# A four-layer hybrid kernel on eight cores: value products of the second attention issued in pieces with six slots of exponentials, GpSimd additions in the last mixture for one lane, eight identity turns ahead of the last heads

## The chip, the cores and the metric

The kernel runs on the 8 NeuronCores of one Trainium2 chip. Each core works on two of the 16 sequences and exchanges nothing with the others. The time of a run is the device time, in microseconds, of the slowest core, from one launch. A core has TensorE (PE, matrix products and turns), VectorE (DVE), ScalarE (ACT), GpSimd (POOL) and SyncE (SP, which only issues transfers here). Each engine runs its own list of instructions in the written order; engines meet only at semaphores.

## The reference

Input x is 16 x 512 x 128 in fp32. Four layers follow each other, each with a layer norm in front and a residual around it:

```
x = x + attn_a(ln(x))      # 16 heads of 64, causal, returns ln(x) + out @ Wo
x = x + ffn(ln(x))         # mixture: 8 experts 128 -> 128, softmax gate, the best 2 kept
x = x + attn_b(ln(x))      # 16 heads of 8, scores * exp(-alpha*|i-j|), then softmax
x = x + ffn(ln(x))         # the same mixture again
```

In `attn_b` the decay multiplies the scores before the softmax, and no mask is applied. In `ffn` all eight expert outputs are computed and weighted by gates of which only two per token are not zero:

```
y   = einsum('bsi,eoi->bseo', x, We) + be
out = einsum('bseo,bse->bso', y, gate_sparse)
```

## The kernel before, in words

The two sequences of a core are its two lanes, l = 0 and 1. All five instruction lists are written by one planner, `run`, from a common grid of slots. A lane passes through the slots of the first attention (`unit_a`), the first mixture (`tail_a`), the head and the units of the second attention (`head_b`, `unit_b`) and the tail with the last mixture (`tail_b`). Lane 1 is `OFFSET` = 4 slots behind lane 0, and in every slot each engine gets lane 0's instructions and then lane 1's. While both lanes are in the units of the second attention, `both_b` writes the slot for both. Nothing is reordered later, so the order in the grid is the order on each engine.

**Second attention.** A unit is 128 queries of one head against all 512 keys. Each lane has 64 units. PE computes the scores (`scores_b`, L1355) into one of three banks that both lanes share in turn. DVE multiplies them by the decay and takes the row maximum (`step_b` of the vector block, L1008). POOL subtracts the maximum (L482). Three slots after the scores PE turns the unit (`turn_b`, L1370), which makes eight small transposes into a pair of banks, with two such pairs in alternation. ACT takes the exponential from there into `probs_t` (`exponentiate_turned`, L658), one slot later. One slot of exponentials holds one head's half of the queries, two units; there are `PT_SLOTS_B` = 5 of them per lane, used in rotation. Eight units, four heads for 256 queries, make a group; a lane has eight groups. `values_by_probs_b` (L1322) forms the value products of a whole group in one block: for each of the four key tiles j, four matmuls, one per head, side by side in four column tiles of the one shared bank. The profile lists each fp32 matmul as two records, so a block is 32 records. It stands in the slot where m % 8 is 1 (m is the slot less the lag of three), so the two lanes' blocks come every four slots in alternation. ACT copies the result to `raw_b` two slots later (`keep_group`, L645). After every second group `turn_quad` (L1330) turns the four heads back and DVE normalises them (`normalise_quad`, L987 and L990) before the other lane may write the shared bank.

The exponentials lie at the start of the tile `probs_t`, called arena there. Behind them stood the plain queries and keys (`qk_f`), whose place is later used for the turned heads (`heads_b_t`) and the raw heads (`raw_b`).

**Tail of a lane.** PE turns the finished heads (`turn_heads_b`, L1410). For lane 1 it first issues `HEAD_TURNS` = 16 turns of the identity matrix (`keep_clock`, L1190), whose result nobody reads, between a wait for the lane's last exponentials and the wait for its normalised heads. Then come the projection (L1417), the residual and statistics on DVE, the inverse deviation on POOL (L433), the normalised input (L815) and its turn (L1111, copied by ACT at L554).

**A mixture.** Every token tile i of four has two products, experts 0 to 3 and 4 to 7, each of three matmuls (L1103 to L1105). The first four products (tiles 0 and 1) are copied by ACT (L689) and mixed by DVE with 16 operations of the form product times gate plus sum (`mix`, L891). The other four (tiles 2 and 3) are scaled by ACT, expert by expert (`scale_product`, L698). PE then sums them with identity matmuls (`sum_scaled`, L1143), together with the bias of the experts, which is a matmul of the turned gates (L1141, or L1157 in `expert_biases`). The turned gates come from PE (`transpose_gates`, L1150) and are copied by ACT (`transposed_gates`, L705). `POOL_SUMS` says for which stage and lane tile 2 is summed by POOL instead (`sum_tile`, L455 three times and L459 once). In the kernel before it does so in the last mixture for both lanes. DVE adds everything together at the end (`finish_mix`, L904); in the last mixture SP then sends the result out.

Of the kernel before, what the change touches and what calls it, by code (L numbers as in the profile page):

```python
# [47 lines left out]
PT_SLOTS_B = 5  # L48
# [10 lines left out]
POOL_SUMS = [[False, False], [True, True]]  # L59
# [26 lines left out]
HEAD_TURNS = 16  # L86
GROUP_AT, KEEP_AT, TURN_AT, NORMALISE_AT = 1, 3, 4, 5
# [34 lines left out]
def hybrid_kernel(nc, x, wq_t, wk_t, wv, wo, bwq_t, bbq, bwk_t, bbk, bwv_t, bbv, bwo_t, bbo, alpha,  # L122
# [5 lines left out]
    with ctx:  # L128
# [81 lines left out]
        qk_f = [t[:, TB:TB + 2 * SEQ].rearrange("p (a q) -> p a q", a=2) for t in arena]  # L210
        heads_b_t, raw_b = [t[:, 0, :] for t in qk_f], [t[:, 1, :] for t in qk_f]
# [322 lines left out]
        def _(act):  # L534
# [172 lines left out]
            def mixture(l, stage, k):  # L707

                if k == NORM_AT[stage] + 4:
                    transposed_input(l, stage, 1)  # L710
                for n, at in enumerate(PRODUCT_AT[:MIXED_PRODUCTS]):
                    if k == GATE_AT[stage] + at + 1:
                        keep_product(l, stage, n)
                if k == GATE_AT[stage] + 2:
                    exponentials(l, stage)
                if 0 <= k - SCALE_AT[stage] < SCALED_PRODUCTS:
                    scale_product(l, stage, MIXED_PRODUCTS + k - SCALE_AT[stage])
                if k == SCALE_AT[stage] + 1:
                    transposed_gates(l, stage)
# [369 lines left out]
        def _(pe):  # L1089
# [218 lines left out]
            def values_by_probs_b(l, r):  # L1308

                pe.wait_ge(ptb_ready[l], GROUP * (r + 1))  # L1310
                g, half = r // 2, r % 2

                if r % 2 == l:
                    if l == 0 and r == 0:
                        pe.wait_ge(vb_ready[1], 1)
                    else:
                        pe.wait_ge(hb_ready[1 - l], (r + l) // 2)
                else:
                    pe.wait_ge(ob_ready[1 - l], r + l)
                for j in range(TILES):  # L1320
                    for hh in range(QUAD):
                        mm = nc.tensor.matmul(shared_bank[ROW * hh:ROW * hh + ROW, HALF * half:HALF * half + HALF], v_b[l][:, j, QUAD * g + hh:QUAD * g + hh + 2, :].rearrange("p h c -> p (h c)"),  # L1322
                                              probs_tb[l][:, (QUAD * r + HEAD_ORDER.index(hh)) % PT_SLOTS_B, j, :], start=(j == 0), stop=(j == TILES - 1))
                mm.then_inc(pvb_done[l], 1)
# [56 lines left out]
            def rest_b(l, n):  # L1381
                m = n - LAG[B]
                if 0 <= m < UNITS:
                    if m % GROUP == GROUP_AT and m > GROUP:
                        values_by_probs_b(l, m // GROUP - 1)
                    if m % (2 * GROUP) == TURN_AT and m > 2 * GROUP:
                        turn_quad(l, m // (2 * GROUP) - 1)

            def step_b(l, n):
                scores_b([(l, n)] if n < UNITS else [])  # L1390
                turn_lanes_b({l: n}, n + OFFSET * l)
                rest_b(l, n)

            def both_b(n):
                scores_b([(0, n[0])] if n[0] < UNITS else [])
                turn_lanes_b(dict(enumerate(n)), n[0])
                scores_b([(1, n[1])] if n[1] < UNITS else [])
                for l in LANES:
                    rest_b(l, n[l])
# [19 lines left out]
            def mixture(l, stage, k):  # L1419
# [10 lines left out]
                if k == SCALE_AT[stage] + 2:  # L1430
                    expert_biases(l, stage)
# [33 lines left out]
            def tail_b(l, k):  # L1465
                if k == 0:
                    values_by_probs_b(l, GROUPS - 1)
# [49 lines left out]
```

## Time and profile before

| | |
|---|---|
| median of 3 runs | 392.16 us (391.2 to 393.73) |
| the profiled execution | 392.2 us |
| span of its slowest core, from first to last instruction | 390.4 us |
| spans of the eight cores | 387.9 to 390.4 us |
| mean granted TensorE clock per core | 0.977 to 0.986 |
| PE busy, share of the span | 340.7 us, 87% |
| ACT busy | 259.6 us, 66% |
| DVE busy | 247.0 us, 63% |
| POOL busy | 182.7 us, 47% |

Times inside the profile are counted from the first instruction of the slowest core. The first attention runs to about 188 us, the first mixture to about 231, the units of the second attention from 243 to about 352, and the last mixture to 388. A record of the timeline gives start, length, engine, line, operation and tile names; a bracket gives the idle time of the engine before it and what released it. Matmul records overlap, since they are pipelined: their length is longer than the pitch from one to the next. The granted clock is given as a share of 2.4 GHz; 0.50 is 1.2 GHz.

### The profile page before, as it was taken

What the parts mean: (1) busy time and instruction counts of PE and PEld (TensorE: products, weight loads), DVE (VectorE), ACT (ScalarE), POOL (GpSimd) and SP (SyncE); (2) the same over time, 40 slices, a digit from 0 to 9 for tenths busy, and PEclk for the clock granted to TensorE, in tenths of its full rate; (3) what the DMA queues carried; (4) which work ended last, traced back from release to release, by engine and by line L of the source; (5) the groups of instructions that cost most, each with busy time, mean ns of one, the idle gap of its engine ahead of it and who ended that gap; (6) DMA issues with size and microseconds to landing.
All of it is one profiled execution on the core that took longest, in us unless ns stands there. A gap on an engine that the chain in (4) does not pass through costs nothing.

```text
span 390.4 us, 10701 instructions; the slowest of 8 cores (387.9 to 390.4 us)
## 1 busy us (share of the span) xinstructions
PE 340.7 (87%) x3708; PEld 251.1 (64%) x3708; DVE 247.0 (63%) x1001; ACT 259.6 (66%) x700; POOL 182.7 (47%) x293
## 2 busy tenths in 40 slices
PE   0587898899889998899899987899999999998993
PEld 0355665666557665665698875666667666766782
DVE  1676655554555455552047795887878878755797
ACT  1349898999999999996203931476767667572382
POOL 2515333433444444444411040898788878772133
PEclk9999899999999999998999999699999999999999
DMA  6830000000000000000000004615114000000001
GB/s 173 234 42 3 0 3 3 1 2 2 3 1 2 3 3 2 2 0 3 2 0 2 0 3 75 121 26 84 26 30 82 6 2 4 2 2 2 1 3 54
DMA packets 11365, 9.78 MB, mean 25 GB/s; under 512 B 2704, under 2 KB 8752, under 8 KB 11312
## 3 DMA queue, kind: packets, MB, share of 16 engines
q1 hardware_dynamic: 9680, 7.86, 10.0%
q10 hardware_dynamic: 1632, 1.25, 1.5%
q8 instruction: 30, 0.49, 0.5%
q14 instruction: 23, 0.19, 0.2%
HBM read 4.38 MB, written 0.52 MB: 13 GB/s over the span
## 4 chain that ended last, share of the span: by engine, by line
PE 65%; DVE 12%; issue 11%; ACT 5%; DMA 4%; POOL 2%; SPq 1%; DVEq 0%; ACTq 0%; POOLq 0%
PE R L1370 9%; PE O L1322 8%; PE O L1218 7%; PE R L1246 7%; PE R L1265 5%; PE O L1103 5%; PE R L1355 5%; PE O L1104 3%; DMA heads_a<-in 3%; PE O L1105 3%; DVE tokens L891 3%; PE R L1304 3%; PE O L1355 2%; ACT units L618 2%; DVE units L931 2%
## 5 line engine op out<-in xcount | busy, mean ns | idle before, releaser
L473 POOL TENSOR_SCALAR units<-units,inverse_sum 128x128 f32<-128x128 f32 (+3 forms) x128 | 66.4, 532 | 98.7 <-DVE inverse_sum L920 98.5
L482 POOL TENSOR_SCALAR units<-units,max_b 128x512 f32<-128x512 f32 x128 | 86.6, 694 | 29.4 <-DVE max_b L1008 29.2
L931 DVE CUSTOM_DVE_ANT_0 units<-R,causal 128x128 f32<-128x128 f32 (+3 forms) x128 | 57.9, 485 | 62.7 <-issue 30.0
L658 ACT ACTIVATE probs_t<-R 128x512 f32<-128x512 f32 x128 | 68.6, 614 | 41.2 <-PE R L1370 40.8
L618 ACT ACTIVATE units<-units,neg_max 128x128 f32<-128x128 f32 (+3 forms) x128 | 72.6, 574 | 5.5 <-DVE neg_max L931 5.5
L1008 DVE CUSTOM_DVE_ANT_0 units<-R,decay 128x512 f32<-128x512 f32 x86 | 56.5, 686 | 14.4 <-issue 11.6
L1370 PE MATMUL R<-ident,units 64*128 64x64 f32 x1024 | 56.2, 230 | 1.4 <-POOL units L482 0.8
L605 ACT ACTIVATE probs_t<-R 128x128 f32<-128x128 f32 (+3 forms) x128 | 49.4, 444 | 6.2 <-PE R L1265 5.9
L1370 PEld LDWEIGHTS R<-ident,units 64*128 64x128 f32 x1024 | 48.7, 142 | 5.5 <-issue 2.1
L1246 PE MATMUL R<-parts 64*128 64x384 f32 (+3 forms) x384 | 48.9, 349 | 0.6 <-ACT probs_t L605 0.5
L1265 PE MATMUL R<-ident,units 64*128 64x64 f32 x640 | 34.2, 229 | 14.0 <-DVE neg_max L931 10.2
L1265 PEld LDWEIGHTS R<-ident,units 64*128 64x128 f32 x640 | 28.9, 141 | 23.0 <-issue 15.0
L1355 PE MATMUL R<-parts 64*128 64x512 f32 x86 | 40.5, 503 | 2.6 <-DMA parts<-heads_a 0.7
L1218 PE MATMUL O<-probs_t,tokens 128*64 128x512 f32 (+3 forms) x256 | 39.3, 450 | 1.5 <-issue 1.5
L1246 PEld LDWEIGHTS R<-parts 64*128 64x128 f32 x384 | 31.2, 189 | 11.2 <-issue 7.5
L1008 DVE CUSTOM_DVE_ANT_0 units<-O,decay 128x512 f32<-128x512 f32 x42 | 28.8, 686 | 8.6 <-issue 8.6
L1322 PE MATMUL O<-probs_t,heads_a 128*32 128x256 f32 x512 | 31.0, 382 | 1.1 <-DVE tokens L990 1.1
L1218 PEld LDWEIGHTS O<-probs_t,tokens 128*64 128x64 f32 x256 | 18.1, 140 | 20.7 <-issue 17.0
L618 ACT ACTIVATION_READ_ACCUMULATOR units<-units,neg_max 128x1 f32 x128 | 27.0, 211 | 0.0
L433 POOL TENSOR_TENSOR rstd<-var_eps,minus_half 128x4 f32<-128x4 f32 x8 | 8.3, 1040 | 38.7 <-DVE var_eps L809 38.7
L1355 PEld LDWEIGHTS R<-parts 64*128 64x128 f32 x86 | 16.4, 198 | 12.3 <-DVE max_b L1008 7.4
L1322 PEld LDWEIGHTS O<-probs_t,heads_a 128*32 128x32 f32 x512 | 16.0, 109 | 12.1 <-issue 3.4
(146 smaller groups left out, 589.1 us busy)
## 6 DMA issues: line engine op xcount, KB each, us to landing
parts<-heads_a SPq DMA_DIRECT2D x58, 64.0 KB, 2.4
heads_a<-in SPq DMA_DIRECT2D x2, 512.0 KB, 10.8
tokens<-in SPq DMA_DIRECT2D x2, 256.0 KB, 6.0
probs_t<-in ACTq DMA_DIRECT2D x2, 256.0 KB, 6.8
probs_t<-in SPq DMA_DIRECT2D x2, 256.0 KB, 9.5
wo_sb<-in SPq DMA_DIRECT2D x1, 512.0 KB, 13.4
out<-tokens SPq DMA_DIRECT2D x4, 128.0 KB, 1.9
decay<-in SPq DMA_DIRECT2D x1, 448.0 KB, 6.8
```

Of the source, the lines that this page charges most:

```text
L473: nc.gpsimd.tensor_scalar(probs_a[l][:, m % P_SLOTS[A], 0:cols], probs_a[l][:, m % P_SLOTS[A], 0:cols], inverse_sum[l][:, m:m + 1], 1.0, A ...
L482: nc.gpsimd.tensor_scalar(logits_b[l][:, m % P_SLOTS[B], :], logits_b[l][:, m % P_SLOTS[B], :], -1.0, max_b[l][:, m:m + 1], ALU.mult, ALU. ...
L618: nc.scalar.activation(probs_a[l][:, e % P_SLOTS[A], 0:cols], probs_a[l][:, e % P_SLOTS[A], 0:cols], ACT.Exp, scale=-1.0, bias=neg_max[l][ ...
L658: nc.scalar.activation(probs_tb[l][:, t // 2 % PT_SLOTS_B, :, P * (i % 2):P * (i % 2) + P].rearrange("p j (a c) -> p a j c", a=2), turned_ ...
L931: nc.vector.tensor_tensor_reduce(out=probs_a[l][:, n % P_SLOTS[A], 0:cols], in0=scores_bank(l, n)[:, 0:cols], in1=causal[:, SEQ - cols:SEQ ...
L1008: nc.vector.tensor_tensor_reduce(out=logits_b[l][:, e % P_SLOTS[B], :], in0=single_bank(l, e), in1=decay[:, first:first + SEQ], scale=1.0, ...
L1218: mm = nc.tensor.matmul(O[l][DK * hh:DK * hh + DK, P * j:SEQ], v_a[l][:, j, DK * (h % V_HEADS):DK * (h % V_HEADS) + DK], probs_t[l][:, h % ...
L1246: mm = nc.tensor.matmul(scores_bank(l, n)[:, 0:cols], q[rows, slot, queries], k[rows, slot, 0:cols], start=(which == 0), stop=(which == 2))
L1265: mm = nc.tensor.transpose(to[:, half, HALF_P * j:HALF_P * j + HALF_P], of[rows, P * j:P * j + P], ident[rows, rows])
L1322: mm = nc.tensor.matmul(shared_bank[ROW * hh:ROW * hh + ROW, HALF * half:HALF * half + HALF], v_b[l][:, j, QUAD * g + hh:QUAD * g + hh + 2 ...
L1355: nc.tensor.matmul(single_bank(l, n), q_stack[l][rows, g, P * i:P * i + P], k_pad[l][rows, 2 * (g % 2) + hh // 2, :], start=True, stop=Tru ...
L1370: mm = nc.tensor.transpose(to[:, half, HALF_P * j:HALF_P * j + HALF_P], of[rows, P * j:P * j + P], ident[rows, rows])
```

## The change

Five edits, in the order of the diff:

- `PT_SLOTS_B` goes from 5 to 6. The sixth slot takes the place where `qk_f` stood, and `qk_f` (and with it the turned heads) now names the same sixth slot. `raw_b` moves to the last row of `heads_a`.
- `values_by_probs_b` gets an argument j and issues one quarter of a block. `GROUP_AT` = [1, 1, 1, 2] places the quarters: three in the slot of the block before, the fourth behind the scores and turns of the next slot. In the tail all four are issued together. The waits stand in front of the first quarter, the signal behind the last.
- `POOL_SUMS` of the last mixture is False for lane 1. POOL's four additions for that lane go. PE sums tile 2's two products with identity matmuls, as in the first mixture.
- `HEAD_TURNS` goes from 16 to 8.
- In the first mixture only, ACT copies the turned gates before it scales the first product, instead of after the second, and PE issues the biases one slot earlier. The last mixture keeps its order.

```
-PT_SLOTS_B = 5
+PT_SLOTS_B = 6
-POOL_SUMS = [[False, False], [True, True]]
+POOL_SUMS = [[False, False], [True, False]]
-HEAD_TURNS = 16
-GROUP_AT, KEEP_AT, TURN_AT, NORMALISE_AT = 1, 3, 4, 5
+HEAD_TURNS = 8
+GROUP_AT = [1, 1, 1, 2]
+KEEP_AT, TURN_AT, NORMALISE_AT = 3, 4, 5
...
-        qk_f = [t[:, TB:TB + 2 * SEQ].rearrange("p (a q) -> p a q", a=2) for t in arena]
-        heads_b_t, raw_b = [t[:, 0, :] for t in qk_f], [t[:, 1, :] for t in qk_f]
+        qk_f = [t[:, TB - 2 * SEQ:TB].rearrange("p (a q) -> p a q", a=2) for t in arena]
+        heads_b_t, raw_b = [t[:, 0, :] for t in qk_f], [t[:, 7, :] for t in heads_a]
...
+                if k == SCALE_AT[stage] and stage == A:
+                    transposed_gates(l, stage)
                 if 0 <= k - SCALE_AT[stage] < SCALED_PRODUCTS:
                     scale_product(l, stage, MIXED_PRODUCTS + k - SCALE_AT[stage])
-                if k == SCALE_AT[stage] + 1:
+                if k == SCALE_AT[stage] + 1 and stage == B:
                     transposed_gates(l, stage)
...
-            def values_by_probs_b(l, r):
-
-                pe.wait_ge(ptb_ready[l], GROUP * (r + 1))
+            def values_by_probs_b(l, r, j):
+
                 g, half = r // 2, r % 2
+                if j == 0:
+                    pe.wait_ge(ptb_ready[l], GROUP * (r + 1))
...
-                for j in range(TILES):
-                    for hh in range(QUAD):
...
-                mm.then_inc(pvb_done[l], 1)
+                for hh in range(QUAD):
...
+                if j == TILES - 1:
+                    mm.then_inc(pvb_done[l], 1)
...
+            def products_b(l, n):
+                m = n - LAG[B]
+                for j, at in enumerate(GROUP_AT):
+                    r, place = divmod(m - GROUP - at, GROUP)
+                    if place == 0 and 0 <= r < GROUPS - 1:
+                        values_by_probs_b(l, r, j)
...
-                if k == SCALE_AT[stage] + 2:
+                if k == SCALE_AT[stage] + 1 + stage:
                     expert_biases(l, stage)
...
                 if k == 0:
-                    values_by_probs_b(l, GROUPS - 1)
+                    for j in range(TILES):
+                        values_by_probs_b(l, GROUPS - 1, j)
```

## Rows read from the trace of the kernel before

**Rows 1.** By stretch: length, busy PE PEld DVE ACT POOL, clock; below, L1322.

```profile
290.76:297.10 6.34, 6.20 (x106) 4.27 (x105) 4.97 (x17) 4.41 (x10) 5.39 (x9) 1.00 0.45 77
...
L1322 PE MATMUL O<-probs_t,heads_a x512: 376/379/404, 257.8 to 357.1; 128*32 128x256 f32 x171
```

**Rows 2.** Waits of DVE and POOL, 251 to 345: total, times, longest.

```profile
DVE units L1008 <- issue: 17.3, 15, 1.7
...
POOL units L482 <- DVE max_b L1008: 15.9, 19, 1.5
```

**Rows 3.** The timeline around one block (start, length, engine, line, form, count).

```profile
290.76 1.93 PE L1322 MATMUL O<-probs_t,heads_a 128*32 128x256 f32 x32
...
292.63 0.49 PE L1355 MATMUL R<-parts 64*128 64x512 f32 x1
...
293.30 0.69 DVE L1008 CUSTOM_DVE_ANT_0 units<-R,decay 128x512 f32<-128x512 f32 x1 [1.37 <-issue]
293.31 0.47 PE L1355 MATMUL R<-parts 64*128 64x512 f32 x1
...
293.43 0.47 PE L1355 MATMUL O<-parts 64*128 64x512 f32 x1
...
293.95 0.69 DVE L1008 CUSTOM_DVE_ANT_0 units<-R,decay 128x512 f32<-128x512 f32 x1
```

**Rows 4.** The chain of waits just ahead of that block.

```profile
290.60 0.17 issue
```

**Rows 5.** The first mixture: timeline, and the gates' copy by line.

```profile
216.41 1.14 ACT L698 ACTIVATE heads_a<-R,gates 128x128 f32<-128x128 f32 x4
...
218.31 1.14 DVE L891 SCALAR_TENSOR_TENSOR tokens<-heads_a,gates,tokens 128x128 f32<-128x128 f32 x4
...
219.03 4.31 ACT L698 ACTIVATE heads_a<-R,gates 128x128 f32<-128x128 f32 x16
...
223.01 0.27 PE L1150 MATMUL O<-ident,gates 128*128 128x128 f32 x1
...
224.22 0.42 DVE L904 TENSOR_TENSOR tokens<-tokens,O 128x256 f32<-128x256 f32 x1 [1.91 <-PE O L1143]
...
231.05 0.42 DVE L904 TENSOR_TENSOR tokens<-tokens,O 128x256 f32<-128x256 f32 x1
...
L705 ACT ACTIVATE gates_t<-O 128x128 f32<-128x128 f32 x4 | 1.5, 364 | 0.0
```

**Rows 6.** The end of the last mixture, lane 1, timeline.

```profile
380.95 1.61 DVE L891 SCALAR_TENSOR_TENSOR tokens<-heads_a,gates,tokens 128x128 f32<-128x128 f32 x2
381.11 2.76 POOL L455 TENSOR_TENSOR heads_a<-heads_a 128x512 f32<-128x512 f32 x3 [0.76 <-ACT heads_a L698]
381.34 0.91 PE L1157 MATMUL O<-be_sb,gates_t 128*128 128x128 f32 x6 [0.26 <-ACT gates_t L705]
...
382.60 1.95 PE L1143 MATMUL O<-heads_a,ident 128*128 128x128 f32 x16
...
383.21 3.70 DVE L891 SCALAR_TENSOR_TENSOR tokens<-heads_a,gates,tokens 128x128 f32<-128x128 f32 x12
...
387.01 0.62 DVE L904 TENSOR_TENSOR tokens<-tokens,O 128x256 f32<-128x256 f32 x2
```

**Rows 7.** The last heads, timeline.

```profile
358.46 1.91 PE L1190 MATMUL R<-ident 128*128 128x128 f32 x16
...
359.35 1.28 DVE L815 TENSOR_SCALAR tokens<-resid,mean_var,rstd 128x128 f32<-128x128 f32 x4
...
361.34 0.59 ACT L554 ACTIVATE parts<-O 128x512 fp32r<-128x512 f32 x1
```

**Rows 8.** By stretch, as rows 1; the granted clock follows POOL's busy time.

```profile
244.00:250.00 6.00, 4.71 (x40) 3.17 (x39) 5.47 (x18) 1.79 (x3) 4.43 (x7) 0.70 0.72 132
250.00:256.00 6.00, 5.79 (x81) 4.92 (x81) 5.55 (x17) 4.32 (x9) 5.87 (x10) 0.73 0.59 98
...
364.10:371.10 7.00, 7.00 (x39) 5.71 (x39) 5.44 (x28) 3.10 (x6) 1.02 (x1) 1.00 0.01 4
```

More of the change, by code:

```diff
@@ L1306, in project_a @@
                 mm.then_inc(woa_done[l], 1)
[L1308 to L1310 removed]
+            def values_by_probs_b(l, r, j):
                 g, half = r // 2, r % 2
[L1313 to L1324 removed]
+                if j == 0:
+                    pe.wait_ge(ptb_ready[l], GROUP * (r + 1))
+                    if r % 2 == l:
+                        if l == 0 and r == 0:
+                            pe.wait_ge(vb_ready[1], 1)
+                        else:
+                            pe.wait_ge(hb_ready[1 - l], (r + l) // 2)
+                    else:
+                        pe.wait_ge(ob_ready[1 - l], r + l)
+                for hh in range(QUAD):
+                    mm = nc.tensor.matmul(shared_bank[ROW * hh:ROW * hh + ROW, HALF * half:HALF * half + HALF], v_b[l][:, j, QUAD * g + hh:QUAD * g + hh + 2, :].rearrange("p h c -> p (h c)"),
+                                          probs_tb[l][:, (QUAD * r + HEAD_ORDER.index(hh)) % PT_SLOTS_B, j, :], start=(j == 0), stop=(j == TILES - 1))
+                if j == TILES - 1:
+                    mm.then_inc(pvb_done[l], 1)
             def turn_quad(l, g):
@@ L1379, in turn_lanes_b, with quads_b @@
                         first = False
-            def rest_b(l, n):
+            def products_b(l, n):
                 m = n - LAG[B]
[L1383 to L1387, printed above, removed]
+                for j, at in enumerate(GROUP_AT):
+                    r, place = divmod(m - GROUP - at, GROUP)
+                    if place == 0 and 0 <= r < GROUPS - 1:
+                        values_by_probs_b(l, r, j)
+            def quads_b(l, n):
+                m = n - LAG[B]
+                if 0 <= m < UNITS and m % (2 * GROUP) == TURN_AT and m > 2 * GROUP:
+                    turn_quad(l, m // (2 * GROUP) - 1)
             def step_b(l, n):
@@ L1391, in step_b @@
                 turn_lanes_b({l: n}, n + OFFSET * l)
-                rest_b(l, n)
+                products_b(l, n)
+                quads_b(l, n)
             def both_b(n):
@@ L1398, in both_b @@
                 for l in LANES:
-                    rest_b(l, n[l])
+                    products_b(l, n[l])
+                    quads_b(l, n[l])
             def turn_heads_b(l):
```

## The prediction

> **What bounds the kernel now.** I began with the page: TensorE is the busiest engine and leads the chain that ended last. Its share of the span does not say what the second attention is worth, so I cut that stretch at the start of each block of value products. One block is 32 records of the line of `values_by_probs_b`, and the 512 records of that line make 16 blocks [rows 1]. Fourteen of them lie in the loop and the last of each lane lies in the tail, because the loop issues groups 0 to 6 of each of two lanes. A plain period from one block to the next is 6.34 us: PE 6.20 us busy, DVE 4.97, ACT 4.41, POOL 5.39 [rows 1]. PE looks full. The view of waits says otherwise: DVE stood idle 17.3 us in 15 waits and POOL 15.9 us in 19, both on work that comes from PE [rows 2]. A busy PE whose customers starve at one place in the period is not the bound everywhere.
>
> The timeline shows the place [rows 3]. A block starts at 290.76 and the next score at 292.63. DVE starts its next mask only at 293.30, after 1.37 us idle, that is 0.67 after that score. The other lane's score follows at 293.31 and is taken up at 293.95, again 0.64 later. The next slot's score is already there at 293.43, 0.80 after the first. So PE alone needs 0.80 us for a slot (two scores, 16 turns), while DVE needs 1.22 (two ops at a pitch of 0.61: 4.97 busy over 8 units and their accumulator reads). After the block PE soon runs ahead again and DVE sets the pace. The loop therefore alternates: PE bound through the block and the slot behind it, DVE bound for the other three slots. Ahead of the block stands 0.17 us in which PE waits for nothing that the profile shows [rows 4].
>
> **Part 1, products in pieces.** The work is the same 32 records. Three quarters stay, one quarter (j = 3) goes behind the next slot. The block's matmuls take 292.63 - 290.76 = 1.87 us [rows 3], so a quarter is 0.47. DVE's hole shrinks by 0.47. Against it stands the piece after the next slot. Count from the first score after the block: its mask runs 0.67 to 1.28, the second lane's 1.32 to 1.93. The third score now comes at 0.80 + 0.47 and, if the changeover of [rows 4] is paid again, 0.17 more: 1.44. With the 0.64 from score to DVE it is usable at 2.08, and the fourth at 1.44 + 0.68 + 0.64 = 2.76. The third mask ends at 2.69 and the fourth at 3.37. Four masks ended before at 0.67 + 4 x 0.61 plus two short gaps, about 3.16. The loss is 0.21 and the net 0.26 per block. If the changeover is only some 0.05 (the piece has none of the block's waits before it) the third score comes at 1.32, the loss is 0.10 and the net 0.37. I take 0.30, between the two: 14 x 0.30 = **-4.2 us**. The bounds are the whole quarter, 14 x 0.47 = -6.6, and the second rival below.
>
> The Trainium skill, page "TensorE: Matmul & The Clock Gate", section "The mechanism" of the part on row and column tiling, says that a weight load overlaps matmuls in flight only where the row groups differ. The products load full-height weights behind half-height turns, so by it every changeover is exposed: the sum would hold 14 x 0.26 = 3.6 and not 14 x 0.37 = 5.2. The trace has the 0.17 for a block with waits and nothing for a piece without.
>
> What covers the rest: the shorter period of about 6.05 still exceeds POOL's 5.39 and ACT's 4.41 [rows 1], and POOL is next, 0.6 us away. ACT's copy of a group stands two slots after the block, so the later last piece is done. Where a quad is turned, DVE's normalising precedes the next block, and it moves with DVE. The piece holds up, on PE, the next slot's scores and turns; that is the loss counted above.
>
> **Six slots of exponentials.** With five, the exponential of the eleventh unit would wait for the last piece; with six it waits two units later. No instruction is added. The keys' and queries' plain copy now lies in the sixth slot and the raw heads in `heads_a`; both were read long before these are written. Cost 0; without the sixth slot ACT would sit behind the piece, at most its 0.64 per block.
>
> **Part 2, lane 1's additions from GpSimd to PE.** Removed: four POOL ops (three adds within the product, one to the residual). What they cost is what DVE loses beside them. In the first mixture, where GpSimd adds nothing, four DVE mix ops take 1.14 [rows 5], a pitch of 0.266. In the last, two ops from 380.95 take 1.61 while POOL's adds run from 381.11, against 0.27 + 0.34 = 0.61: 1.0 lost. The twelve from 383.21 take 3.70 against 11 x 0.266 + 0.34 = 3.27: 0.43 lost [rows 6]. DVE would end 1.43 earlier. Lane 0's adds, and what they cost, stay. Added on PE: tile 2's two products are summed there (16 matmul records) and its bias is issued with the first, while one of three biases leaves the earlier group. At 0.112 us per record (16 records in 1.95 us, of which the last is 0.27 long, [rows 5, 6]), from 381.34: two biases 0.45, product 4 with its bias 1.11, product 5 0.89, product 6 1.11, product 7 0.89, the last starting late enough that ACT's scaling is done. That is 4.45, so PE's sums end at 385.8, visible at about 386.0. The final DVE adds started at 387.01 after DVE's own mixing [rows 6]; now they follow PE: **-1.0 us**. Ends: -1.4 (PE not late) and -0.3 (sums at a pitch of 0.15).
>
> **Part 3, eight turns instead of sixteen.** The 16 identity turns last from 358.46, 1.91 us with their latency; eight fewer save 0.9 on PE. But the next steps wait for others: DVE finishes lane 0's normalised input at 359.35 + 1.28 = 360.63. ACT's copy of that input started at 361.34, behind PE's turns and its own copy of the heads [rows 7]. It can start at 360.63 + about 0.4 = 361.04: **-0.3 us**, ends 0 and -0.7.
>
> **Part 4, gates copied first in the first mixture.** ACT's four scalings of lane 0 began at 216.41. The copy of the gates (0.36 us, [rows 5]) plus 0.15 for PE's turn now stands in front, so product 4 is kept 0.5 later, and PE's last product of lane 0 needs its bank. Of this about 0.3 reaches lane 0's final add, which DVE waited 1.91 us for at 224.22. For lane 1 ACT now waits in order for the gates' turn that PE issues at 223.01; before, it was scaling lane 1 from about 221.2, in the run of 16 from 219.03 [rows 5]. That loses ACT 2.1 us and delays PE's last product of lane 1 by 0.6, but lane 1's final add at 231.05 had DVE's own mixing in front of it, and PE's sums end about 1 us earlier. PE's biases only change places. **+0.3 us**, ends 0 and +0.8.
>
> Sum against the profiled execution's own 392.2 us (span 390.4 and 1.8 around it; the median of the runs is 392.16): 392.2 - 4.2 - 1.0 - 0.3 + 0.3 = **387.0 us**.
>
> **Rivals.**
> 1. The whole quarter is won: DVE never feels the piece, because the score behind it is still in time. For it: PE is 0.42 per slot faster than DVE. Against: the arithmetic above leaves 0.1 to 0.2 of hole. 392.2 - 6.6 - 1.0 = 384.6.
> 2. Slower: PE is the bound after all, 6.20 of 6.34 busy [rows 1], and the split only adds a changeover of 0.17 in 14 places. +2.4 - 1.0 = 393.6. It decides from the point where piece and changeover together put PE's path above DVE's in the slots behind too; against it stand DVE's waits [rows 2], which PE's full busy share would not remove.
> 3. A new wait eats most of it (DVE at the piece, ACT's order, a quad's normalising), 0.10 per block: 392.2 - 1.4 - 1.0 = 389.8. For it: in quad periods DVE has normalising as well as eight masks.
> 4. The clock falls in the last heads, since eight turns less leave PE emptier. The granted clock was 0.70 in 244 to 250 and 0.73 in 250 to 256, after a stretch in which PE waited; at half speed that is (0.30 + 0.27) x 6 x 2 = 6.8 us at 1.2 GHz instead of 2.4. PE is busy 7.00 of 7.00 us in 364.1 to 371.1 [rows 8], so 6.8 us at half speed there cost 3.4: 387.0 + 3.4 = 390.4. Against: now the clock holds through that passage with little work between. The Trainium skill, same page, section "What's actually happening", has the low clock as the default that activity releases; by it this rival would come if the activity left is too little, and the trace has no run with eight turns.
>
> **Chances.** Forecast 0.45, rival 1 0.18, rival 2 0.10, rival 3 0.20, rival 4 0.07. The range of 8 in 10 reaches from 384.2 (rival 1 with a little more at the end) to 391.0, taking in rivals 3 and 4 and leaving out rival 2. A measurement of this kernel can tell about 1% from no change: faster is below 388.3, slower above 396.1. The forecast (ends 385.5 to 388.6) gives 0.42 of its 0.45 and rival 1 its 0.18: faster 0.60. Rivals 2 to 4 mostly lie within 1%; slower, with the clock falling on top of rival 2 or the loop's clock hurt, 0.05; within 1%, 0.35.
>
> **What would show it.** The period from block to block falls from 6.34 to about 6.05; DVE's 17.3 us of waits [rows 2] to about 13; the block lasts 1.40 us with a piece of 0.47 one slot later. If the period is 5.87, rival 1; 6.5, rival 2. Two mix ops beside lane 1's sums take 0.61, twelve take 3.27, and the final adds wait for PE. The turns last 0.9 us less, and the clock of the last mixture tells rival 4. Lane 0's final add of the first mixture comes up to 0.3 later relative to its logits. The forecast fails if the piece costs DVE more than the quarter gives.

## The result and the profile after

The changed kernel takes 390.69 us (median of 20 runs, 388.75 to 392.37), the kernel before 392.48 (20 runs). The ratio is 0.9957, 95% interval 0.9947 to 0.9967: faster by 0.43%, 1.7 us. One of the 20 runs before was in a slow state, at 403.8 us, and is left out of the ratio. The prediction was 387.0, a gain of 1.3%. The time lies in the range of 384.2 to 391.0, but in the case "within 1%", not in the case that was forecast. The profiled execution took 390.51 us, with a span of 388.7 on its slowest core, core 2. The other cores' spans run from 385.2 to 387.6: lane 0's final addition of the first mixture starts between 221.6 and 224.1 us, so most of that lies ahead of the second attention. Lines stand 1 to 10 further down in the changed kernel: products L1325 (L1322), scores L1359, turns L1374, DVE's mask L1011, mixing L894, final additions L907, identity turns L1193.

The timeline of core 2, columns as in [rows 3]: one block, the last heads, the end of the last mixture.

```profile
290.24 1.50 PE L1325 MATMUL O<-probs_t,heads_a 128*32 128x256 f32 x24
...
291.68 0.50 PE L1359 MATMUL R<-parts 64*128 64x512 f32 x1
...
292.36 0.69 DVE L1011 CUSTOM_DVE_ANT_0 units<-R,decay 128x512 f32<-128x512 f32 x1 [0.92 <-issue]
...
292.39 0.28 PE L1374 MATMUL R<-ident,units 64*128 64x64 f32 x2
...
292.77 0.64 PE L1325 MATMUL O<-probs_t,heads_a 128*32 128x256 f32 x8
...
293.01 0.69 DVE L1011 CUSTOM_DVE_ANT_0 units<-R,decay 128x512 f32<-128x512 f32 x1
...
293.34 0.49 PE L1359 MATMUL O<-parts 64*128 64x512 f32 x1
...
294.01 0.69 DVE L1011 CUSTOM_DVE_ANT_0 units<-O,decay 128x512 f32<-128x512 f32 x1 [0.30 <-issue]
...
294.14 0.47 PE L1359 MATMUL R<-parts 64*128 64x512 f32 x1
...
294.66 0.69 DVE L1011 CUSTOM_DVE_ANT_0 units<-R,decay 128x512 f32<-128x512 f32 x1
...
356.87 1.04 PE L1193 MATMUL R<-ident 128*128 128x128 f32 x8
...
380.30 0.60 DVE L894 SCALAR_TENSOR_TENSOR tokens<-heads_a,gates,tokens 128x128 f32<-128x128 f32 x2
...
381.55 3.23 DVE L894 SCALAR_TENSOR_TENSOR tokens<-heads_a,gates,tokens 128x128 f32<-128x128 f32 x12
...
385.46 0.42 DVE L907 TENSOR_TENSOR tokens<-tokens,O 128x256 f32<-128x256 f32 x1 [0.68 <-PE O L1146]
```

The block is now 24 records, and 8 follow a slot later. DVE's hole of 1.37 us [rows 3] has become two, 0.92 and 0.30. The piece starts 1.09 us behind its slot's first score, where an ordinary slot is followed by the next score after 0.80 (293.34 to 294.14). At the end, the two mixing operations beside lane 1's sums take 0.60 instead of 1.61 and the twelve 3.23 instead of 3.70 [rows 6]. The final addition, which before had DVE's own work in front of it, now waits 0.68 us for PE.

By stretch (columns as rows 1) on cores 2 and 3:

```profile
core 2 of [0, 1, 2, 3, 4, 5, 6, 7], span 388.7 us
...
290.24:296.55 6.31, 6.17 (x106) 4.04 (x105) 5.10 (x17) 4.54 (x10) 5.41 (x9) 1.00 0.46 78
...
361.00:366.00 5.00, 5.00 (x22) 4.22 (x23) 3.89 (x21) 1.20 (x2) 1.02 (x1) 0.66 0.01 2
...
core 3 of [0, 1, 2, 3, 4, 5, 6, 7], span 385.2 us
...
361.00:366.00 5.00, 5.00 (x26) 3.86 (x24) 4.04 (x20) 3.02 (x6) 1.02 (x1) 1.00 0.00 2
```

The period is 6.31 us where 6.34 was [rows 1] and 6.05 was forecast. In the last heads PE's granted clock fell on core 2 (0.66) and held on core 3 (1.00). It fell on six of the eight cores; before, it held on all eight.

The waits from 251 to 345 us, core 2:

```profile
DVE units L1011 <- issue: 14.9, 27, 1.2
POOL units L483 <- DVE max_b L1011: 14.2, 31, 1.0
```

DVE's 17.3 us in 15 waits [rows 2] are 14.9 in 27: where DVE had one long wait it now has two shorter ones, and their sum is little less. The forecast was 13.

**Two ways to measure by.** The cores' different starts hide small gains in the span. So I read in every profiled execution, core by core, two stretches of time: the loop's way, from the first score of the second attention to the start of the last block, and the end's way, from there to the start of lane 1's final additions. Before: 112.2 to 112.6, and 31.47 to 31.50. After: 110.7 to 111.1, and 30.31 on the two cores that keep the clock, about 31.5 on the six that lose it. So the loop gained 1.5 us, the end 1.2, and the clock takes the 1.2 back on six cores.

### The profile page after: what moved, and what is told of

Its sections match the earlier page's. It is cut to its first block, busy times and chain, and to the rows that moved or that the text cites. A ratio compares the mean times of both kernels' runs of the same rounds, so it can differ in the third digit from the quotient of the medians.

```text
span 388.7 us, 10713 instructions; the slowest of 8 cores (385.2 to 388.7 us)
## 1 busy us (share of the span) xinstructions
PE 341.5 (88%) x3716; PEld 249.7 (64%) x3716; DVE 246.8 (63%) x1001; ACT 261.2 (67%) x700; POOL 180.0 (46%) x289
## 4 chain that ended last, share of the span: by engine, by line
PE 68%; issue 10%; DVE 8%; ACT 6%; DMA 4%; POOL 2%; SPq 1%; DVEq 0%; ACTq 0%; POOLq 0%
PE R L1374 9%; PE O L1325 9%; PE O L1221 7%; PE R L1249 7%; PE R L1268 5%; PE O L1106 5%; PE R L1359 4%; DMA heads_a<-in 3%; PE O L1107 3%; PE O L1108 3%; PE R L1307 3%; PE R L1106 2%; ACT units L619 2%; PE O L1359 2%; DVE units L934 2%
## 5 line engine op out<-in xcount | busy, mean ns | idle before, releaser
L1011 DVE CUSTOM_DVE_ANT_0 units<-R,decay 128x512 f32<-128x512 f32 x86 | 57.0, 687 | 13.6 <-issue 10.8
L1374 PE MATMUL R<-ident,units 64*128 64x64 f32 x1024 | 59.4, 231 | 1.2 <-POOL units L483 1.2
L1374 PEld LDWEIGHTS R<-ident,units 64*128 64x128 f32 x1024 | 50.8, 142 | 5.4 <-POOL units L483 2.1
L1268 PE MATMUL R<-ident,units 64*128 64x64 f32 x640 | 34.2, 229 | 14.0 <-DVE neg_max L934 10.5
L1268 PEld LDWEIGHTS R<-ident,units 64*128 64x128 f32 x640 | 29.0, 141 | 23.0 <-issue 14.9
L1359 PE MATMUL R<-parts 64*128 64x512 f32 x86 | 40.8, 503 | 2.0 <-DVE max_b L1011 0.9
L1325 PE MATMUL O<-probs_t,heads_a 128*32 128x256 f32 x512 | 33.8, 384 | 1.6 <-DVE tokens L993 1.6
L1011 DVE CUSTOM_DVE_ANT_0 units<-O,decay 128x512 f32<-128x512 f32 x42 | 28.9, 688 | 7.0 <-issue 7.0
L1359 PEld LDWEIGHTS R<-parts 64*128 64x128 f32 x86 | 16.5, 198 | 12.6 <-issue 7.1
L1325 PEld LDWEIGHTS O<-probs_t,heads_a 128*32 128x32 f32 x512 | 14.0, 109 | 13.6 <-issue 6.7
```

The source lines that it names most:

```text
L1011: nc.vector.tensor_tensor_reduce(out=logits_b[l][:, e % P_SLOTS[B], :], in0=single_bank(l, e), in1=decay[:, first:first + SEQ], scale=1.0, ...
L1268: mm = nc.tensor.transpose(to[:, half, HALF_P * j:HALF_P * j + HALF_P], of[rows, P * j:P * j + P], ident[rows, rows])
L1359: nc.tensor.matmul(single_bank(l, n), q_stack[l][rows, g, P * i:P * i + P], k_pad[l][rows, 2 * (g % 2) + hh // 2, :], start=True, stop=Tru ...
L1374: mm = nc.tensor.transpose(to[:, half, HALF_P * j:HALF_P * j + HALF_P], of[rows, P * j:P * j + P], ident[rows, rows])
```

## The experiments

Each is the changed kernel with the edit shown, or the kernel before with one part; "sixteen turns" is `HEAD_TURNS = 16`.

**The parts alone.** `pieces_only` has the cut products and the six slots, sixteen turns, GpSimd's additions and the gates as before; `pool_only`, `turns8_only` and `gates_only` are the kernel before with one part:

```diff
 pool_only    -POOL_SUMS = [[False, False], [True, True]]
              +POOL_SUMS = [[False, False], [True, False]]
 turns8_only  -HEAD_TURNS = 16
              +HEAD_TURNS = 8
 gates_only   +if k == SCALE_AT[stage] and stage == A:
              +    transposed_gates(l, stage)
              ...
              -if k == SCALE_AT[stage] + 1:
              +if k == SCALE_AT[stage] + 1 and stage == B:
              ...
              -if k == SCALE_AT[stage] + 2:
              +if k == SCALE_AT[stage] + 1 + stage:
```

> The kernel before with the products in pieces and six slots, all else as before. Theory (the changeover eats the quarter): the way from the first score of the second attention to the last block is 110.8 us against 112.4, ratio 0.996. Rival (the loop gain was larger and was lost later by the other edits, as I predicted 4.2): ratio 0.989 to 0.991. Third: the loop gain came from the other edits, ratio 1.000.

> The kernel before with GpSimd's additions of the last mixture for lane 0 alone, all else as before. Theory (GpSimd's adds hold up VectorE's mixing, and TensorE has room): the way from the identity turns to the last add falls by 1.0 to 1.2, VectorE's twelve mix operations take 3.23 and the final add waits 0.7 for TensorE; ratio 0.997. Rival (TensorE's added sums eat all of it): ratio 1.000, with VectorE waiting 1.5 at the end.

> The kernel before with eight identity turns instead of sixteen and nothing else. Theory (the clock): the clock falls in the last mixture on most cores; the way from the identity turns to the last add goes from 28.55 to 28.55 - 0.3 + 1.2 = 29.5, ratio 1.002. Rival (eight turns are enough by themselves, the fall needs the rest of the change): clock 1.00 throughout, way 28.25, ratio 0.999.

> The kernel before with the gates copied first (and the biases one slot earlier) in the first mixture, all else as before. Theory (my part 4): lane 0's final add of the first mixture comes up to 0.3 later counted from its logits, lane 1's not later; ratio 1.000 to 1.001. Rival (the earlier copy helps TensorE, which no longer waits for it): 0.3 to 0.7 earlier, ratio 0.998 to 0.999. Third (no effect on either final add): 1.000.

Measured: pieces 0.9957 [0.9944, 0.9971], the loop's way 1.5 shorter, the end's way unchanged at 31.50 where the clock holds. Additions 0.9974 [0.9961, 0.9987], the end's way 30.55 where it holds, that is -0.93, the loop's unchanged. Eight turns 1.0005 [0.9989, 1.0020], the end's way 31.20 (-0.30) on six cores and 32.45 on two whose clock fell. Gates 0.9992 [0.9983, 1.0000], nothing in either way where the clock holds. In `pieces_only`, `pool_only` and `gates_only`, all with sixteen turns, it fell on one core each, and there the end's way is 1.2 longer. From the first product of the gates' logits to lane 0's final addition of the first mixture it is 18.80 to 18.83 us before and 18.82 to 18.85 with the gates first, to lane 1's 25.65 and 25.67. The timeline of `gates_only`, core 4, shows why nothing comes of it:

```profile
216.29 0.28 ACT L705 ACTIVATE gates_t<-O 128x128 f32<-128x128 f32 x1
...
216.47 1.13 ACT L698 ACTIVATE heads_a<-R,gates 128x128 f32<-128x128 f32 x4
...
218.47 0.61 PE L1159 MATMUL O<-be_sb,gates_t 128*128 128x128 f32 x4
...
223.04 0.28 ACT L705 ACTIVATE gates_t<-O 128x128 f32<-128x128 f32 x1 [1.86 <-PE O L1152]
...
223.94 0.42 DVE L906 TENSOR_TENSOR tokens<-tokens,O 128x256 f32<-128x256 f32 x1 [1.93 <-PE O L1145]
```

Both delays are there: ACT starts its scaling 0.37 later counted from the logits (11.38 against 11.01; 0.5 was forecast), and waits 1.86 us for lane 1's gates. But lane 0's last addition waits for PE, which never ran out of work: its biases came 0.6 us sooner (13.38 us behind the logits instead of 13.97), between two expert products, and its final sums follow its own queue.

**What a cut costs, and whether the place of the cut matters.** Halves, both with sixteen turns:

```diff
-GROUP_AT = [1, 1, 1, 2]
+GROUP_AT = [1, 1, 2, 2]      # halves
+GROUP_AT = [1, 2, 3, 4]      # spread: a quarter behind each of four slots
```

> The changed kernel with sixteen turns, and the blocks cut in two halves (two quarters in the block's slot, two one slot later) instead of three quarters and one. Theory (each cut costs a changeover of about 0.4 on TensorE, whatever the size of the piece): the hole behind the block is 0.45 smaller again, but a hole of 0.8 opens behind the second piece; period 6.3 to 6.4, way from the first score to the last block 110.8 to 112. Rival (my prediction's arithmetic without a changeover, VectorE's hole is what counts): the period falls by another 0.2 to 0.3, way 107 to 108.

> The changed kernel with sixteen turns, and the block cut into four single quarters, one behind each of four slots. Theory (every cut costs TensorE a changeover of about 0.4, namely 0.3 in which the turns must drain and 0.1 ahead of the products): four slots then take 4 x (0.80 + 0.47 + 0.39) = 6.6 us, VectorE is never behind for long, and the way from the first score to the last block is 114 to 116 against 110.9. Rival (no changeover; the piece counts with its 0.47 alone): four slots take VectorE's pace or 4 x 1.27 = 5.1, period 5.1 to 5.5, way 98 to 104.

Halves: 0.9955 [0.9943, 0.9968], the loop's way 110.8 to 111.1, that of the quarter. Timeline of `halves`, core 3:

```profile
290.67 1.07 PE L1325 MATMUL O<-probs_t,heads_a 128*32 128x256 f32 x16
...
291.68 0.50 PE L1359 MATMUL R<-parts 64*128 64x512 f32 x1
...
292.35 0.69 DVE L1011 CUSTOM_DVE_ANT_0 units<-R,decay 128x512 f32<-128x512 f32 x1 [0.48 <-issue]
...
292.76 1.07 PE L1325 MATMUL O<-probs_t,heads_a 128*32 128x256 f32 x16
...
293.76 0.50 PE L1359 MATMUL O<-parts 64*128 64x512 f32 x1
...
294.44 0.69 DVE L1011 CUSTOM_DVE_ANT_0 units<-O,decay 128x512 f32<-128x512 f32 x1 [0.73 <-issue]
```

From the start of products to the next score it is 0.57 us for 8 records (292.77 to 293.34 above), 1.01 and 1.00 for 16, 1.44 for 24 and 1.87 for 32 [rows 3]: 0.43 for each eight and 0.14 for each run of them. Ahead of a piece PE stands 0.29 longer than between ordinary slots (1.08 here, 1.09 above, against 0.80), since the products begin only behind the slot's last turn (292.39 + 0.28 = 292.67, then 0.10), where an ordinary slot's next score starts among the turns. So one cut costs PE 0.43 us, as much as the quarter brings forward. The Trainium skill, page "TensorE: Matmul & The Clock Gate", section "The mechanism", has a weight load overlap matmuls in flight only where the row groups differ; by that rule the full-height products must wait for the half-height turns, and the trace agrees, with 0.10 between the last turn and the piece. Inside a block the trace does not follow that rule: the products too load full-height weights one after the other, and yet 24 of them take 1.50 us although one record is 0.38 long [rows 1]. So the price of 0.43 is measured, and that the row groups are its cause is not shown. In `halves` DVE's two holes are 0.48 and 0.73, in the quarter 0.92 and 0.30: their sums are 1.21 and 1.22. Between these two cuts the choice decides only where DVE waits.

Spread: 415.43 us, 1.0582 [1.0555, 1.0608], the loop's way 132.8 to 138.1 where 114 to 116 was expected. More was lost than changeovers explain, and the waits of `spread`, core 3, 251 to 345 us, say where:

```profile
ACT heads_a L646 <- PE O L1325: 29.4, 10, 3.9
```

and its timeline:

```profile
303.59 0.38 ACT L646 ACTIVATE heads_a<-O 128x256 f32<-128x256 f32 x1 [2.93 <-PE O L1325]
...
305.09 0.71 PE L1374 MATMUL R<-ident,units 64*128 64x64 f32 x16 [1.15 <-ACT probs_t L659]
...
306.56 0.49 PE L1359 MATMUL O<-parts 64*128 64x512 f32 x1
...
308.15 0.50 PE L1359 MATMUL R<-parts 64*128 64x512 f32 x1
```

The last quarter now ends behind the slot in which ACT, in order, copies the group. ACT stood 2.9 us before that copy with exponentials queued behind it, and PE's turns then waited for their bank. So this run mixes two effects, and says nothing of finer cuts by themselves. The slots with a piece show the one I was after: 1.59 us from score to score (306.56 to 308.15), where the rows above give 0.80 + 0.29 + 0.57 = 1.66.

**A score moved ahead of the block instead.** Lane 0's next score is issued in front of the products, with whole blocks (`early_whole`) or the quarter cut off (`early_pieces`), sixteen turns:

```diff
+if block_slot(n) and n[0] + 1 < UNITS:
+    scores_b([(0, n[0] + 1)])
...
```

> The changed kernel with sixteen turns and whole blocks (no piece behind the next slot), but lane 0's score of the next slot is issued ahead of the block instead of behind it. Its bank is free by then. Theory (the loop's loss is VectorE's hole behind the block, TensorE itself has room): the hole falls from 1.37 by one mask, 0.61, the period from 6.34 to about 5.75, way from the first score to the last block about 104 to 105, ratio to before about 0.975. Rival (TensorE's own work sets the period, as its 97% busy share says): the period stays at 6.3, ratio 0.995.

> The same early score, with the products in pieces as in the changed kernel. Theory (the piece costs a changeover, and with the early score there is less of a hole for the shorter block to win): period within 0.1 of that with whole blocks, way from the first score to the last block within 1.5 us of it. Rival (the two gains add up): another 0.1 per block, 1.5 us less than with whole blocks.

Measured 1.0066 [1.0053, 1.0078] and 1.0050 [1.0038, 1.0063]; the loop's way 115.7 and 115.5. The two lie as close together as expected, but neither the 104 to 105 that I expected nor the rival's 6.3 per period came. Timeline of `early_whole`, core 5:

```profile
293.46 0.50 PE L1359 MATMUL R<-parts 64*128 64x512 f32 x1
...
293.89 1.93 PE L1325 MATMUL O<-probs_t,heads_a 128*32 128x256 f32 x32
...
295.75 0.71 PE L1374 MATMUL R<-ident,units 64*128 64x64 f32 x16
...
296.27 0.47 PE L1359 MATMUL O<-parts 64*128 64x512 f32 x1
...
296.92 0.69 DVE L1011 CUSTOM_DVE_ANT_0 units<-R,decay 128x512 f32<-128x512 f32 x1 [1.68 <-issue]
...
300.55 0.64 PE L1325 MATMUL O<-probs_t,heads_a 128*32 128x256 f32 x8
```

The score at 293.46 feeds DVE once, but behind the block there is then no score, only the slot's 16 turns. The next score comes 1.86 + 0.52 = 2.38 us behind the block's start, where before it came after 1.87. DVE's hole is 1.68 and the period 6.66 (the view ends at 301, so only 8 records of the next block are counted). A score moved forward is missing where it stood.

**PE as the new bound of the end.** Sixteen turns, and no additions on GpSimd in the last mixture:

```diff
-POOL_SUMS = [[False, False], [True, False]]
+POOL_SUMS = [[False, False], [False, False]]
```

> The changed kernel with sixteen turns and no additions on GpSimd in the last mixture, for either lane. Theory (with lane 1's sums on TensorE, it and no longer VectorE sets the end, by the 0.7 us that the last add waited): VectorE ends its mixing 1.5 earlier, TensorE up to 1.8 later; the way from the identity turns to the last add grows from 27.6 to 28.5 or more. Rival (VectorE held up by the adds is still the bound): it falls to 26.5.

0.9953 [0.9938, 0.9968], the end's way 31.55, where with lane 0's additions on GpSimd it is 30.55. `no_pool`, core 5:

```profile
381.02 3.23 DVE L894 SCALAR_TENSOR_TENSOR tokens<-heads_a,gates,tokens 128x128 f32<-128x128 f32 x12
...
385.44 0.42 DVE L907 TENSOR_TENSOR tokens<-tokens,O 128x256 f32<-128x256 f32 x1 [1.19 <-PE O L1146]
```

DVE is no faster than with the change, and waits longer for PE: lane 0's sums too are now on PE, and its last ones come 1.0 us later. Of the three divisions tried, one lane on GpSimd has the shortest end.

**The turns and the clock.** First sixteen turns with the rest of the change:

> The changed kernel with sixteen identity turns ahead of the last heads again. Theory (the clock): in the changed kernel six of eight cores fell to the lower clock in the last mixture, and on those the way from the identity turns to the last add was 28.6 us against 27.4 on the two cores that kept their clock. With sixteen turns no core falls; the way is 27.4 + 0.3 (the later heads) = 27.7 on all cores, and the time is about 0.9 below the changed kernel, ratio to before 0.993. Rival (the fall comes from the denser loop or the shorter tail, not from the turns): the clock still falls on most cores, the way stays near 28.9, ratio 0.997.

It gave 0.9923 [0.9895, 0.9950], with a fall on one core only. Then six more turns in the gap ahead of lane 0's projection, in which PE waits, with sixteen and with eight turns:

```diff
+if l == 0:
+    keep_clock(R[1][0], FILL_TURNS)      # FILL_TURNS = 6
```

> The changed kernel with sixteen turns, and six more identity turns where TensorE waits 0.7 us for ScalarE's copy of lane 0's turned heads. Theory (what lets the clock fall in the last mixture is the emptiness of TensorE around the last heads): no core falls, the way from last block to last add stays 30.55 on all eight, median at or below that with sixteen turns alone by 0 to 0.5. Rival (the six turns delay the heads): way 30.9 or more. Third (the fall does not depend on that stretch): one or two cores fall as with sixteen alone.

> The changed kernel as it is, with eight turns, and six identity turns where TensorE waits for ScalarE's copy of lane 0's turned heads. Theory (emptiness around the last heads): most cores keep the clock, way from last block to last add 30.3 on them; time 1 us below the changed kernel, ratio to before 0.992 or less. Rival (only the turns right ahead of the last heads count): six of eight cores fall as in the changed kernel, way 31.5, ratio 0.996.

0.9923 [0.9903, 0.9944] with one core fallen, and 0.9941 [0.9920, 0.9961] with seven. Six turns in the earlier gap do not hold the clock; eight more right ahead of the last heads do on most cores. Since `halves`, also with sixteen, had timed like eight, I ran the number of turns by itself on one chip (`HEAD_TURNS` = 8, 12, 16, 24):

> The changed kernel once more, eight turns. If the eight turns decide, the granted clock falls behind them on most cores again (5 to 8 of 8), the way from the last block's start to lane 1's last addition is 31.5 us there and 30.3 where it holds, and the ratio to the kernel before is 0.9955. If the six of eight was chance, 0 to 3 cores fall and the ratio is 0.993.

> Twelve turns. If the number of turns decides, fewer cores fall than with eight, 1 to 4 of 8; the way at the end is about 30.4 us where the clock holds, and the ratio lies between those of eight and sixteen, 0.994. If it does not, as many fall as with eight.

> Sixteen turns with the rest of the change. If the number of turns decides, 0 or 1 core falls, the way at the end is 30.55 us, and the ratio is 0.9925, 1 us faster than with eight. If it does not, the ratio is that of eight turns within 0.001.

> Twenty-four turns. If sixteen were enough, no core falls and the way at the end is 0.6 to 0.9 us longer than 30.55 (eight turns of 0.11 us stand ahead of the last heads): ratio 0.9945. If the turns never mattered, the same, but then again8 is the fastest of the four.

| turns | cores whose clock fell | whole way, mean of 8 cores | time, us | ratio |
|---|---|---|---|---|
| 8 | 7 | 142.27 | 389.97 | 0.9948 [0.9930, 0.9965] |
| 12 | 5 | 141.91 | 389.91 | 0.9946 [0.9930, 0.9962] |
| 16 | 2 | 141.74 | 389.58 | 0.9942 [0.9925, 0.9959] |
| 24 | 0 | 142.31 | 390.25 | 0.9955 [0.9936, 0.9973] |

(The whole way, from first score to lane 1's last additions, is 143.85 before.) The stretch of the last heads, core 5, with 8 turns:

```profile
361.00:366.00 5.00, 5.00 (x19) 4.05 (x20) 3.80 (x21) 1.87 (x4) 1.02 (x1) 0.66 0.01 2
```

and with 24:

```profile
361.00:366.00 5.00, 4.92 (x29) 4.07 (x29) 3.93 (x22) 2.41 (x5) 1.02 (x1) 1.00 0.01 2
```

The number of turns changes how many cores fall, but the whole range is worth 0.7 us, and the four times cannot be told apart. The 0.9923 of `turns16` was partly luck: its own way gives 0.9943 (-2.24 us in 392). A fall costs 1.2 us of a core; yet the slowest core sets the time, and with sixteen turns too it was a fallen one (core 6, span 388.3; in `turns16` core 2, 389.0). Between a fallen core with eight turns (end's way 31.5) and a held one with sixteen (30.6) lie 0.9 us, and the device gets back less.

Last, whether the cut in the loop has a part in it:

> The kernel before with eight turns, once more. If the 2 of 8 was chance, 5 to 7 cores fall now; if not, 0 to 3. The way at the end is 31.2 us where the clock holds and 32.45 where it falls; ratio 0.999 to 1.001.

> Cut products and six slots with eight turns, the rest as before. If the cut in the loop makes the fall, 5 to 7 cores fall, the way at the end is 32.4 us there, and the ratio is 0.9975 (the loop's 1.5 us less some 1 us). If lane 1's additions make it, 0 to 3 cores fall and the ratio is 0.995 to 0.996.

Eight turns with whole blocks: two cores fell again, 1.0001 [0.9991, 1.0011]. Eight turns with the cut products, GpSimd and gates as before: six fell, the end's way about 32.45 there, 0.9982 [0.9972, 0.9991] where sixteen turns have 0.9957. So the fall belongs to the cut and the turns together: with eight turns and whole blocks 2 and 2 of 8, with cut ones 6, 7, 7 and 6.

By what the cut leads to the fall, the clock column shows. The changed kernel, core 2, whose last block starts at 353.93:

```profile
250.50:253.07 2.57, 2.57 (x36) 2.34 (x34) 2.35 (x9) 1.18 (x3) 2.57 (x5) 0.50 0.65 108
253.07:362.30 109.23, 103.51 (x1668) 71.06 (x1667) 84.73 (x298) 71.18 (x141) 82.81 (x120) 1.00 0.14 24
362.30:365.71 3.41, 3.41 (x9) 2.71 (x10) 2.36 (x14) 1.15 (x2) 1.02 (x1) 0.50 0.01 2
...
353.93:362.13 8.20, 7.18 (x72) 5.41 (x72) 5.71 (x30) 1.58 (x3) 2.26 (x2) 1.00 0.01 2
```

and `turns8_again`, core 7, whose clock held and whose last block starts at 353.49:

```profile
250.98:360.21 109.23, 103.24 (x1657) 72.92 (x1655) 82.12 (x290) 69.81 (x141) 82.72 (x121) 1.00 0.14 25
360.21:363.60 3.39, 3.12 (x20) 2.83 (x21) 2.85 (x17) 0.70 (x2) 0.57 (x1) 1.00 0.01 2
...
353.49:361.69 8.20, 7.17 (x72) 5.41 (x72) 5.70 (x30) 1.58 (x3) 2.26 (x2) 1.00 0.01 2
```

In the 8.2 us from the last block on PE does the same work on both, so that work alone does not decide. What differs is when the clock had last risen, early in the loop (253.07 and 250.98). In every run but `spread` and the two with an early score, each fall in the last heads began 109.23 us after the core's own last rise. With eight turns (six runs, 48 cores) the clock fell on 30 of the 31 cores where that instant lay 8.2 to 9.0 us behind the start of the last block, as on core 2 (8.37), and on none of the 17 where it lay at 6.7 to 7.3, as on core 7 (6.72), or at 10.0 to 10.5. With sixteen (nine runs, 72 cores) it fell on the seven cores at 8.7 to 9.1 and on no other; with twenty-four on none, at 8.1 to 8.8. With whole blocks the instant lies at 6.6 to 7.3 on 32 of 40 cores; the cut makes the loop 1.5 us shorter and so brings most cores to 8.0 to 8.8. By these rows the cut leads to the fall through the very time that it saves, and more turns narrow the stretch in which a core can fall. No run changes the loop's length by other means, so this rests on where the cores fell.

**The ledger.** Mean whole way of eight cores less that of before, as a ratio to 392.2, against the time measured: changed kernel -1.75 us, 0.9955 (0.9957); pieces -1.31, 0.9967 (0.9957); additions -0.81, 0.9979 (0.9974); gates +0.10, 1.0003 (0.9992); eight turns +0.03, 1.0001 (1.0005); pieces with eight turns -0.88, 0.9978 (0.9982); no GpSimd -1.50, 0.9962 (0.9953); `early_whole` +2.47, 1.0063 (1.0066); halves -2.42, 0.9938 (0.9955). All but two of these lie inside the interval measured; the gates miss theirs by 0.0003 and `halves` by 0.0005.

## Why the prediction missed

**The pieces, -4.2 forecast, -1.5 measured: the step that failed.** The places were right: the block is 24 records, the hole fell by the quarter (0.45 for 0.47), the loss stands at the third mask. What was mis-sized is the changeover of the piece: 0.05 to 0.17 us in the sum, 0.43 measured. I took the third score at 1.32 to 1.44 behind the first; it comes at 1.66 (291.68 to 293.34): 0.80 for the slot, 0.29 until the turns have drained, 0.57 for the piece. The fourth mask therefore ends at 2.98 + 0.61 = 3.59 where I had 3.37, and of the 0.47 gained 0.43 goes. In this period 0.03 is left. Over the 13 periods from 257.69 to 342.83 (85.1 us on every core, against 86.4 to 86.5 before) it is 0.10 each, and with the fourteenth, 4.39 us instead of 4.58, it is 1.5 us. The periods repeat in fours: 6.35, 6.33, 6.74 and 7.18 us before, 6.27, 6.30, 6.55 and 7.17 now. So the arithmetic above explains the second, the plain one of [rows 3]; most is won in the third, in which a quad is turned and normalised, and why it wins 0.19 and the fourth nothing was not followed. The 0.17 of [rows 4] is idle time that the chain reports in front of a block. It is not the whole cost of passing between two kinds of matmul, which only a difference of start to start shows. Rival 3 had this gain, 0.10 per block; it names "DVE at the piece" first, and in the plain period that is where the loss sits. For it spoke the quads' normalising, yet one of the two kinds of period with a quad wins most; what ACT's order costs was not measured apart. Rival 1 is refuted, for the piece is felt. Rival 2 put the changeover too low (0.17), yet is refuted too: PE's path stays short enough in the slots behind, and the way is shorter than before.

**Six slots, 0 forecast.** Not run alone: whether they were needed, and that they cost nothing, is not shown, and the gain of `pieces_only` contains whatever they do.

**The additions, -1.0 forecast, -0.93 measured.** Right in size and in kind: DVE's 1.43 appear (0.60 and 3.23 us), PE's sums set the end, and the final addition waits for them. The sum put that addition 1.0 us sooner, and `no_pool` shows the bound from the other side. What held DVE was GpSimd's additions beside it. Of the two operations that took 1.61 [rows 6] the first was done in its usual time, and the second alone lost the 1.0 us, beside the first and longest of the three additions (before, core 4):

```profile
381.11 1.31 POOL L455 TENSOR_TENSOR heads_a<-heads_a 128x512 f32<-128x512 f32 x1 [0.76 <-ACT heads_a L698]
381.21 1.35 DVE L891 SCALAR_TENSOR_TENSOR tokens<-heads_a,gates,tokens 128x128 f32<-128x128 f32 x1
...
382.49 0.61 DVE L904 TENSOR_TENSOR tokens<-tokens,O 128x256 f32<-128x256 f32 x2
382.49 0.73 POOL L455 TENSOR_TENSOR heads_a<-heads_a 128x256 f32<-128x256 f32 x1
```

The Trainium skill, page "SBUF — State Buffer", section "SBUF: two separate sides", tells of an exclusive lock for a whole instruction between a GpSimd operation that reads SBUF and a DVE operation with two SBUF inputs; by that rule the second operation is held until the addition ends, and the trace agrees: it ends 0.14 us after it (382.56 and 382.42), where alone it takes 0.34. The two final additions of the last rows, with one input in SBUF and one in PSUM (`O`), were not held: 0.61 us, and 0.60 on the changed kernel with no addition beside them.

**Eight turns, -0.3 forecast, -0.30 measured where the clock holds.** Rival 4, to which I gave 0.07, came true on six of eight cores. Its price was put too high: 1.2 us for a core, not 3.4. I had taken the low level to last 6.8 us, as in 244 to 256; the row shows 0.66 over 5 us, that is 3.4 us at 1.2 GHz, in which PE falls 1.7 behind, and 1.2 of it reaches the end. My argument against it, that the clock holds through that passage now, leaned on a kernel with sixteen turns and whole blocks, the two things that the change takes away. With the fall the end's gain of 1.2 is lost on most cores.

**Gates first, +0.3 forecast, 0.0 measured** (0.02 in the trace). ACT's delays are there, a little smaller than worked out (0.37 and 1.86 for 0.5 and 2.1); the step from "product 4 is kept later" to the final addition is wrong, as PE had other work and got its biases earlier.

The sum of what was found: -1.5 in the loop, -1.2 at the end where the clock holds and 0 where it fell, on six of eight. That is -1.5 on the cores that mostly set the time, and -1.7 was measured. Of the 5.2 us forecast, 2.7 never came from the pieces and 1.2 was given back by the clock; against that 0.3 of a cost did not arise, and the rest is rounding and which core is slowest.

The best versions, `turns16` and `fill16` (0.9923 each; `turns16` repeated 0.9942), beat the kernel before. Their ways are 0.4 to 0.7 us shorter than those of the changed kernel, which the times alone don't show.

## What to carry to other kernels

Before a block of matmuls is cut to feed a starved engine, price the cut from start to start: how long after the first score the next kind of matmul can begin, and how much longer each run takes than its records. Here the cut costs what a quarter gives, and two halves came to the same as three quarters and one. Fill work that holds the clock should be taken away last and counted core by core, for the slowest core decides, and a loss on one core of eight is enough. Count it again after every gain ahead of it: 1.5 us saved in the loop was enough to bring most cores to where the clock falls.

## What the runs showed of the hardware

- A run of full-height products behind half-height turns costs 0.43 us beyond its records: 0.14 at its end and 0.29 for the turns to drain.
- With one program and the same data the granted clock fell in the last heads on some cores and held on others, and the share of fallen cores went with the number of turns: 7, 5, 2 and 0 of 8 for 8, 12, 16 and 24. The falls came 109.23 us after the same core's last rise, with PE busy 7.17 to 7.18 of the 8.2 us ahead on fallen and held cores alike, so a loop made 1.5 us shorter raised them from 2 of 8 to 6 or 7.
- A DVE operation that takes 0.34 us alone took 1.35 beside a GpSimd addition of 1.31 that had started 0.10 before it. DVE's final additions, which read `O` from PSUM, were not held beside one of 0.73: two of them took 0.61 there and 0.60 without.
